# Attention context loaded and used in two column halves; the first half of tile 0's feed-forward input handled in two quarters

**Profiler page.** One profiled execution on the slowest core, in us unless ns is written; L12 is line 12 of the kernel. 1 busy time (PEld: TensorE's weight loads), 2 busy tenths in 40 slices (PEclk: granted clock), 3 DMA queues, 4 the chain that ended last, 5 costly groups with the idle time before them and its releaser, 6 DMA issues.

```text
span 77.7 us, 1341 instructions; the slowest of 8 cores (77.1 to 77.7 us)
## 1 busy us (share of the span) xinstructions
PE 71.3 (92%) x358; PEld 51.6 (66%) x358; DVE 59.4 (76%) x135; ACT 54.5 (70%) x63; POOL 6.6 (8%) x19
## 2 busy tenths in 40 slices
PE   2994999889999799999999999999999999999960
PEld 2982763479858358765556755676768877888850
DVE  0000458975898999999999998899994979894970
ACT  0700046599999499999999999565999699682000
POOL 4000000991040040000000000000000000000000
DMA  0888999999999999499963858997000000000043
GB/s 0 214 197 291 329 289 304 337 337 325 329 363 363 333 333 329 118 282 274 236 245 59 287 211 244 312 202 299 4 0 8 0 4 0 0 0 0 0 149 121
DMA packets 3174, 15.02 MB, mean 193 GB/s; under 512 B 352, under 2 KB 1120, under 8 KB 1632
## 3 DMA queue, kind: packets, MB, share of 16 engines
q1 hardware_dynamic: 2592, 14.29, 58.6%
q10 hardware_dynamic: 576, 0.66, 2.7%
HBM read 14.42 MB, written 0.52 MB: 192 GB/s over the span
## 4 chain that ended last, share of the span: by engine, by line
PE 69%; ACT 11%; DMA 8%; issue 4%; DVE 4%; SPq 0%; ACTq 0%
PE bank L367 38%; PE bank L398 17%; DMA ctxt<-ctx_t 8%; ACT sign L543 5%; PE bank L382 5%; PE bank L416 2%; PE bank L451 2%; PE bank L441 2%; DVE nmax L656 2%; ACT L603 2%; ACT probs L558 2%; PE bank L433 1%; ACT sign L553 1%; PE bank L346 1%; DVE probs L663 1%
## 5 line engine op out<-in xcount | busy, mean ns | idle before, releaser
L543 ACT ACTIVATE sign<-raw 128x2048 fp32r<-128x2048 f32 x12 | 22.6, 1922 | 0.0
L367 PE MATMUL bank<-sign,in_lo 128*128 128x512 f32 x64 | 19.5, 433 | 0.0
L367 PE MATMUL bank<-sign,in_hi 128*128 128x512 bf16 x64 | 16.8, 388 | 0.6 <-ACT in_hi L566 0.6
L367 PEld LDWEIGHTS bank<-sign,in_lo 128*128 128x128 f32 x64 | 12.0, 188 | 3.7
L367 PEld LDWEIGHTS bank<-sign,in_hi 128*128 128x128 f16 x64 | 5.7, 99 | 7.2 <-issue 2.6
L553 ACT ACTIVATE raw<-raw 128x2048 f32<-128x2048 f32 x5 | 9.6, 1923 | 0.0
L651 DVE TENSOR_REDUCE abs_sums<-raw 128x1 f32<-128x2048 f32 x4 | 9.1, 2277 | 0.0
L585 ACT CAST hid_hi<-bank 128x512 fp32r<-128x512 f32 x8 | 4.7, 591 | 5.6 <-PE bank L382 5.6
L398 PE MATMUL bank<-sign,hid_hi 128*128 128x512 f32 x28 | 7.9, 403 | 0.0
L398 PE MATMUL bank<-sign,hid_lo 128*128 128x512 f32 x28 | 7.7, 402 | 0.0
L424 PE MATMUL bank<-warm 128*128 128x128 f32 x28 | 5.6, 364 | 1.5 <-DVE warm L825 1.5
(11 more groups left out here) (79 smaller groups left out, 100.1 us busy)
## 6 DMA issues: line engine op xcount, KB each, us to landing
raw<-w_t SPq DMA_DIRECT2D x12, 1024.0 KB, 12.5
xs<-x_rows SPq DMA_DIRECT2D x1, 512.0 KB, 7.1
xt<-x_cols SPq DMA_DIRECT2D x1, 512.0 KB, 8.3
ctxt<-ctx_t ACTq DMA_DIRECT2D x1, 256.0 KB, 3.6
ctxt<-ctx_t SPq DMA_DIRECT2D x1, 256.0 KB, 6.0
out<-outs SPq DMA_DIRECT2D x2, 128.0 KB, 1.8
out<-outs ACTq DMA_DIRECT2D x2, 128.0 KB, 1.9
wkb<-wk_b SPq DMA_DIRECT2D x1, 129.0 KB, 3.3
```

Source lines behind the costliest of these rows:

```text
L367: mm = nc.tensor.matmul(UP_BANK[u][y][:], (in_hi, in_lo)[part][:, t, k, :], upper_halves(signs) if part == HI else signs, start=(k == 0 an ...
L543: nc.scalar.activation(sign[j][:], raw[j % RING][:], ACT.Sign).then_inc(signed[j], 1)
```

**Old kernel.**

| | before |
|---|---|
| median of 3 runs, us | 80.09 (79.88 to 80.23) |
| the profiled execution's own time, us | 79.28 |
| its span from first to last instruction (slowest core), us | 77.7 (all cores 77.1 to 77.7) |
| granted TensorE clock, all cores | 1.000 |
| PE busy, whole span | 71.3 us (92%) |
| PE busy, 5.2 to 7.6 us | 1.33 of 2.40 |
| PE busy, 7.6 to 26 us | 17.15 of 18.40 |
| PE busy, 26 to 34 us | 7.97 of 8.00 |
| PE busy, 34 to 75 us | 41.00 of 41.00 |
| DVE / ACT busy, whole span | 59.4 / 54.5 us |

**Reference program.**

```python
def _L0_xattn_ref(teacher_logits, teacher_features, Wq, bq, Wk, bk):
    query = jnp.einsum('bnc,dc->bnd', teacher_features, Wq) + bq     # features: 4 x 512 x 256
    key = jnp.einsum('bnc,dc->bnd', teacher_features, Wk) + bk       # d = 128
    energy = jnp.einsum('bnd,bmd->bnm', query, key)                  # 512 x 512 per batch
    attention = jax.nn.softmax(energy, axis=-1)
    return jnp.einsum('bln,bmn->blm', teacher_logits, attention)

def _quant_act(x):                                                   # groups of 64, QB = 127
    s = jnp.clip(jnp.max(jnp.abs(xg), axis=-1, keepdims=True), EPS, None)
    q = jnp.round(jnp.clip(xg * (QB / s), -QB, QB)) * (s / QB)

def _bitlinear(x, w):                                                # weights: sign(w) * mean(|w|)
    return _quant_act(x) @ _quant_weight_1b(w).T

h = jax.nn.silu(_bitlinear(x, w1)) * _bitlinear(x, w2)               # 512 -> 2048
return _bitlinear(h, w3)                                             # 2048 -> 512

x = x + _L0_xattn_ref(_layernorm(x), ctx_1024, Wq, bq, Wk, bk)
x = x + _L0_ffn_ref(_layernorm(x), w1, w2, w3)
```

**Patch.** The context is laid out in memory as two column halves, each with all channels. Both are loaded on ScalarE's queue; Wq moves to SyncE's queue, behind Wk. TensorE computes K of the first column half, Q of the first half, K of the second half, the first 256 columns of energy block 0, Q of the second half, and then the rest of the energies (block 1 in two pieces as well). K is copied out in two halves. In the feed-forward input of tile 0, the first 256 columns are rounded, multiplied back, turned and stored in two quarters of 128 columns; the second half stays whole. Of the two filler products among those of K, one is left, and of the three before the first turn, two.

```diff
 PIECES = [(0, NT - 1), (NT - 1, NT)]
+IN_PIECES = [[(0, 1), (1, 2), (2, 4)], [(0, 2), (2, 4)]]
 HID = 4
...
     x_in = nc.dram_tensor("x_rows", [P, RT, N], F32, kind="ExternalInput").ap()
-    ctx_in = nc.dram_tensor("ctx_t", [CT, P, N], F32, kind="ExternalInput").ap()
+    ctx_in = nc.dram_tensor("ctx_t", [2, P, CT, HALF], F32, kind="ExternalInput").ap()
     xt_in = nc.dram_tensor("x_cols", [P, NT, ROWS], F32, kind="ExternalInput").ap()
...
         wqt = sb("wqt", [P, CT, D], at=early)
-        ctxt = sb("ctxt", [P, CT, N], at=early)
+        ctxt = sb("ctxt", [P, 2, CT, HALF], at=early)
         kt = sb("kt", [P, N], at=early)
...
         bank = [stack.enter_context(nc.psum_tensor(f"bank{i}", [P, CH], F32)) for i in range(8)]
-        K_BANK, Q_BANK = bank[0], [bank[1], bank[2]]
+        K_BANK, Q_BANK = [bank[0], bank[7]], [bank[1], bank[2]]
         ENERGY_BANK = [bank[3], bank[4], bank[5], bank[6]]
...
-        IN_BANK = [[bank[6], bank[5]], [bank[5], bank[6]]]
+        IN_BANK = [[bank[6], bank[2], bank[5]], [bank[5], bank[6]]]
         UP_BANK = [[bank[1], bank[2]], [bank[3], bank[4]], [bank[7], bank[0]], [bank[1], bank[2]], [bank[3], bank[4]],
...
         wk_loaded, wq_loaded, x_loaded, xt_loaded = (sem(n) for n in ("wk_loaded", "wq_loaded", "x_loaded", "xt_loaded"))
-        ctx_loaded = [sem(f"ctx{c}_loaded") for c in range(CT)]
+        ctx_loaded = [sem(f"ctx{h}_loaded") for h in range(2)]
         raw_loaded = [sem(f"raw{s}_loaded") for s in range(RING)]
...
             sp.dma_start(wkb[:], wkb_in).then_inc(wk_loaded, 16)
-            sp.dma_start(ctxt[:, 1, :], ctx_in[1]).then_inc(ctx_loaded[1], 16)
+            sp.dma_start(wqt[:], wq_in).then_inc(wq_loaded, 16)
             sp.dma_start(xs[:], x_in).then_inc(x_loaded, 16)
...
                 elif i == 1:
-                    pe.wait_ge(in_lo_done, 2 * RT)
+                    pe.wait_ge(in_lo_done, len(IN_PIECES[0]) + len(IN_PIECES[1]))
                 else:
...
-            def turn_input(t, h):
-                pe.wait_ge(in_deq_done, 2 * t + h + 1)
-                if t == 0 and h == 0:
+            def turn_input(t, n):
+                pe.wait_ge(in_deq_done, len(IN_PIECES[0]) * t + n + 1)
+                first, last = IN_PIECES[t][n]
+                if t == 0 and n == 0:
                     pe.wait_ge(exp_done, NT)
-                elif t == 0:
+                elif t == 0 and n == 2:
                     pe.wait_ge(x1_ready[0], 2)
-                else:
-                    pe.wait_ge(in_lo_done, 2 - h)
-                for k in range(NT // 2):
-                    col = h * HALF + k * P
-                    mm = nc.tensor.transpose(IN_BANK[t][h][:, k * P:(k + 1) * P], in_deq[:, t, col:col + P], ident[:])
+                elif t == 1:
+                    pe.wait_ge(in_lo_done, len(IN_PIECES[0]))
+                for k in range(first, last):
+                    mm = nc.tensor.transpose(IN_BANK[t][n][:, (k - first) * P:(k - first + 1) * P],
+                                             in_deq[:, t, k * P:(k + 1) * P], ident[:])
                 mm.then_inc(in_turned, 1)
...
                         pe.wait_ge(pt_ready[2 * u + y], 1)
+                        if (u, y) == (0, UP):
+                            pe.wait_ge(in_lo_done, 2)
                     elif u == 2:
...
                 for k in range(first, last):
-                    if k % (NT // 2) == 0:
-                        pe.wait_ge((in_hi_done, in_lo_done)[part], 2 * t + 2 * k // NT + 1)
+                    if k in (lo for lo, _ in IN_PIECES[t]):
+                        piece = [lo for lo, _ in IN_PIECES[t]].index(k)
+                        pe.wait_ge((in_hi_done, in_lo_done)[part], len(IN_PIECES[0]) * t + piece + 1)
                     signs = sign[NCH * y + c][:, k * CH:(k + 1) * CH]
...
-            pe.wait_ge(warm_ready, 1)
-            keep_warm(WARM, bank[7])
...
-            pe.wait_ge(wk_loaded, 16)
-            for c in range(CT):
-                pe.wait_ge(ctx_loaded[c], 16)
-                mm = nc.tensor.matmul(K_BANK[:], wkb[:, c * D:(c + 1) * D], ctxt[:, c, :], start=(c == 0),
-                                      stop=(c == CT - 1))
-                if c == CT - 1:
-                    mm.then_inc(k_done, 1)
-                keep_warm(1, bank[7])
-            pe.wait_ge(wq_loaded, 16)
-            for h in range(2):
+            def keys(h):
                 for c in range(CT):
-                    mm = nc.tensor.matmul(Q_BANK[h][:, 0:HALF], wqt[:, c, :], ctxt[:, c, h * HALF:(h + 1) * HALF],
+                    mm = nc.tensor.matmul(K_BANK[h][:, 0:HALF], wkb[:, c * D:(c + 1) * D], ctxt[:, h, c, :],
+                                          start=(c == 0), stop=(c == CT - 1))
+                mm.then_inc(k_done, 1)
+            def queries(h):
+                for c in range(CT):
+                    mm = nc.tensor.matmul(Q_BANK[h][:, 0:HALF], wqt[:, c, :], ctxt[:, h, c, :],
                                           start=(c == 0), stop=(c == CT - 1))
...
-            pe.wait_ge(k_ready, 1)
-            for i in range(NT):
+            def energies(i, first, last):
                 h, r = divmod(i * P, HALF)
-                if r == 0:
-                    pe.wait_ge(q_ready[h], 1)
-                nc.tensor.matmul(ENERGY_BANK[i][:], qt[:, h, r:r + P], kt[:], start=True,
-                                 stop=True).then_inc(energy_done, 1)
+                pe.wait_ge(q_ready[h], 1)
+                pe.wait_ge(k_ready, last)
+                cols = slice(first * HALF, last * HALF)
+                mm = nc.tensor.matmul(ENERGY_BANK[i][:, cols], qt[:, h, r:r + P], kt[:, cols], start=True, stop=True)
+                if last == 2:
+                    mm.then_inc(energy_done, 1)
+            pe.wait_ge(warm_ready, 1)
+            keep_warm(WARM, ENERGY_BANK[3])
...
+            pe.wait_ge(wk_loaded, 16)
+            pe.wait_ge(ctx_loaded[0], 16)
+            keys(0)
+            keep_warm(1, ENERGY_BANK[3])
+            pe.wait_ge(wq_loaded, 16)
+            queries(0)
+            pe.wait_ge(ctx_loaded[1], 16)
+            keys(1)
+            energies(0, 0, 1)
+            queries(1)
+            energies(0, 1, 2)
+            energies(1, 0, 1)
+            energies(1, 1, 2)
+            energies(2, 0, 2)
+            energies(3, 0, 2)
...
             wide_values(1)
-            keep_warm(3, UP_BANK[0][0])
+            keep_warm(2, UP_BANK[0][0])
             turn_input(0, 0)
-            project(1, GATE, HI, 0, 2)
             turn_input(0, 1)
-            project(0, GATE, HI, 0, 2)
+            project(1, GATE, HI, 0, 1)
+            project(0, GATE, HI, 0, 1)
+            project(1, GATE, HI, 1, 2)
+            turn_input(0, 2)
+            project(0, GATE, HI, 1, 2)
             project(1, UP, HI, 0, 2)
...
-            def store_input_hi(t, h):
-                nc.scalar.copy(half_blocks(in_hi, t, h),
-                               blocks(IN_BANK[t][h][:])[:, 0:NT // 2, :])._wait_ge(in_turned, 2 * t + h + 1).then_inc(in_hi_done, 1)
+            def store_input_hi(t, n):
+                first, last = IN_PIECES[t][n]
+                nc.scalar.copy(in_hi[:, t, first:last, :], blocks(IN_BANK[t][n][:])[:, 0:last - first, :])._wait_ge(
+                    in_turned, len(IN_PIECES[0]) * t + n + 1).then_inc(in_hi_done, 1)
...
-            act.dma_start(ctxt[:, 0, :], ctx_in[0]).then_inc(ctx_loaded[0], 16)
-            act.dma_start(wqt[:], wq_in).then_inc(wq_loaded, 16)
+            for h in range(2):
+                act.dma_start(ctxt[:, h, :, :], ctx_in[h]).then_inc(ctx_loaded[h], 16)
             nc.scalar.activation(first_exp[:], warm[:, 0:1], ACT.Exp)._wait_ge(warm_ready, 1).then_inc(table_ready, 1)
...
             store_input_hi(0, 1)
+            store_input_hi(0, 2)
             take_sign(4)
...
-            def half(ap, h):
-                return grouped(ap)[:, h * G // 2:(h + 1) * G // 2, :]
-            def half_spread(ap, h):
-                return ap[:, h * G // 2:(h + 1) * G // 2].unsqueeze(2).to_broadcast([P, G // 2, GROUP])
-            def round_input(t, h):
-                nc.vector.tensor_tensor(half(in_int[:, t, :], h), half(cen[:, t, :], h), half_spread(in_inv[:, t, :], h),
+            def groups_of(t, n):
+                return slice(IN_PIECES[t][n][0] * G // NT, IN_PIECES[t][n][1] * G // NT)
+            def part_of(ap, gs):
+                return grouped(ap)[:, gs, :]
+            def part_spread(ap, gs):
+                return ap[:, gs].unsqueeze(2).to_broadcast([P, gs.stop - gs.start, GROUP])
+            def round_input(t, n):
+                gs = groups_of(t, n)
+                nc.vector.tensor_tensor(part_of(in_int[:, t, :], gs), part_of(cen[:, t, :], gs), part_spread(in_inv[:, t, :], gs),
                                         ALU.mult)._wait_ge(in_inv_done, t + 1).then_inc(in_int_done, 1)
-            def dequantise_input(t, h):
-                dve.wait_ge(in_int_done, 2 * t + h + 1)
```

(26 more changed lines are left out.)

**Outcome.** About level: a run takes 0.36% less time than it did.

| | before | after |
|---|---|---|
| median, us (20 runs each) | 80.10 | 79.78 |
| ratio of the two | | 0.9964 (0.9947 to 0.9982) |
| the profiled execution's own time, us | 79.28 | 79.52 |
| its span, slowest core, us | 77.7 | 78.0 |

The kernel is 0.29 us faster (80.10 times 0.0036), and the interval excludes zero; about 0.65 us was forecast. All ratios and all means over cores leave out the executions in which a die ran at a lower clock (near 88 us) and the few others more than 1.5% above their kernel's fastest. One profiled execution stands for each kernel, and this time the one of after is the longer. The trace is therefore read for where a lead arises and where it goes, and the times of all executions for how much.

What follows compares the result with a forecast made beforehand. The prediction took TensorE, without gaps from 26.03 us, to bound the kernel through the start of tile 0's products. Head 0.7 us, quarters perhaps 0.1, some given back: net about 0.65, so 79.4 us, range 78.9 to 80.1.

Steps and rivals of the forecast that it cites:

- the attention head: Attention head of the kernel: first row maximum starts between 10.5 and 11.4 us, likeliest near 10.9, against 11.59; gain 0.7 us.
- the quarters: Feed-forward input of tile 0: quarters cut the copy behind them, saving perhaps another 0.1 us, hidden without the head's gain.
- a little given back: VectorE: more small instructions, with its tile 1 input ending at 31.32 us, little before TensorE turns it; no separate size.
- The prediction's first step: TensorE from 26.03 us: no gap to speak of, so the end moves only with the start of tile 0's products.
- 2.7 us of work: Attention head after the second context half lands: six TensorE pieces of 0.43, about 2.6 us, plus 0.1.
- the case in which Wq comes no earlier than the context: Attention head: the first Q half is added to the work after the second context half lands, making 3.55 us.
- lower bound of 10.5 us: First row maximum on VectorE: 7.9 landing plus 0.9, 0.4 and 1.3, the last for statistics after K's copy.
- the things that could slow the context: ScalarE's queue: second context half competes with 512 KB of x, lands near 9 us; about 80.6 us; slower 0.13.

**Why the gain was less than half of the forecast.**

The forecast was 79.4 us, about 0.65 under 80.1: 0.7 from the attention head, 0.1 from the quarters, a little given back. Measured were 79.78 us and a ratio of 0.9964 (0.9947 to 0.9982), so 0.29 us.

**Main cause: the lead at the first product was 0.3 to 0.6 us where 0.8 was forecast, and the weight stream took a part of it back.** With the waits for late weights removed from both kernels, the change was worth 0.41 us of the program's time; with them, 0.29. So two steps of the prediction failed: the 0.7 us for the head, and that nothing behind the first product could take a lead back. How the shortfall divides between them hangs on what is counted. On the mean of the eight cores the waits took 0.33 of 0.49 us, which is clear of the spread of the executions. On the slowest core, which sets the time, they took 0.17 of 0.41, which is not.

**The weight stream.** The prediction's first step was that TensorE has no gap after its first product at 26 us, so that the end moves with that product. But no gap didn't mean that nothing else could bind: in the kernel before, weight chunk 3 had landed only 0.4 to 1.3 us ahead of its use, and for chunk 7 VectorE already waited about 1 us on two cores. VectorE's absolute sums of weight chunks 3, 6 and 7 feed TensorE's scale products, and these chunks land when the stream of 1 MB transfers delivers them; a head that is earlier doesn't bring them earlier. After the change VectorE waited for chunk 3 on seven of eight cores (up to 0.65 us; on none before). Between the slowest core of after and the slowest of before a lead of 0.57 us at the first product had become minus 0.17 some 8.5 us later, at the first product behind the first scale product; between the medians of the cores, 0.27 had become minus 0.12. That the waits cost time was shown with all three sums made to read a chunk that had landed long before: the changed kernel fell to 0.9899 (0.9871 to 0.9927) of the time before, the kernel before with the same edit to 0.9950 (0.9917 to 0.9983). With the sum of chunk 3 alone made so, the mean core gained 0.25 of the 0.51 us that all three brought the changed kernel, and the slowest core nothing (0.9961 against 0.9964); in the one trace of it the slowest core had lost 0.71 us to chunk 7.

**The head gained half of its term at most.** The prediction put the first row maximum near 10.9 us on the slowest core, against 11.59 before. It started at 11.23: 0.36 us gained, not 0.7. Between the medians of the cores it is 0.18 (11.21 to 11.03), and over three traces with the old head and five with the new one 0.23 (11.21 to 11.63 against 11.03 to 11.44), so the overlap is large and the exact size open. Two things stood in the way.

- The prediction let only 2.7 us of work follow the landing of the second context half, and named 3.55 us as the case in which Wq comes no earlier than the context. On the slowest core that case came nearly true: Wq landed at 7.23 us and TensorE began Q's first half at 7.37, while the second context half landed at 7.58 (put at 7.9, so 0.3 too late). Q's first half then stood in front of K's second, and the maximum came 3.65 us after the landing.
- The prediction's lower bound of 10.5 us let the statistics of x follow K's copy, and put the arrival of x itself at nothing; x stood only among the things that could slow the context. On four of the eight cores VectorE stood idle for 0.12 to 0.64 us until the 512 KB of x had landed, at 9.38 to 10.14 us, and the maximum started 1.20 to 1.26 us behind the start of the statistics. In eight traces x landed at 9.06 to 9.95 us, median of the cores, with the old head and the new alike (the earliest is the one trace of before). With 0.1 us to the start of the statistics and 1.2 us for them, the maximum can't start before about 10.4 to 11.2 us at such landings: no order of K and Q alone brings it earlier. An earlier x or a later place for the statistics was not tried.

**The quarters gained more and cost more than said.** They brought 0.20 us between the first row maximum and the first product (14.43 to 14.23 us, median of the cores; 14.23 with the quarters alone too), where 0.1 was said. From there to the last low products of tile 0 the new order took 0.16 us of it back (7.01 against 6.85 us; 7.01 with the quarters alone), a cost that the prediction had looked for on VectorE. VectorE's extra instructions delayed nothing: on the slowest core tile 1's input ended at 30.96 us, 0.36 earlier than before. Alone, the quarters gave 1.0013 (0.9986 to 1.0040) and the context part 0.9995 (0.9971 to 1.0019).

**Why chunk 3 in particular.** This is shown in part only. It landed 4.2 us after chunk 2 instead of 2.6. A 16 KB transfer of instructions that had begun at 24.1 to 25.1 us began at 27.4 to 29.5, while chunk 3 was on its way. It moved with the number of TensorE's instructions ahead of it: with 16 fewer it began at 22 to 23 us, chunk 3 landed 3.2 us after chunk 2, and chunk 4 came 0.8 later instead. The Trainium skill, "Runtime: NRT & Kernel Launch", section "Instruction fetch mechanics", has the instruction memory refilled in 16 KiB blocks over a DMA queue of the sequencer's own; the size agrees with the trace, and so does a queue apart from that of the weights. And the Trainium skill, "DMA: Bandwidth & Descriptors", section "Why a DMA increments its semaphore by 16 and not by 1", has a transfer complete only when each of its engines has written: in the trace of the kernel before 15 of chunk 2's 16 parts had landed by 26.6 us (core 0), and the last came at 27.5. For chunk 3 after the change one late part is not the whole account: the last part was at most 0.73 us behind, and the fifteenth was itself over 0.7 us later than before. With the quarters alone the instruction transfer lay inside chunk 2's, and chunk 3 still landed at 31.09 us, as in the changed kernel. The moment of this transfer didn't set the time either, for the kernel with 16 instructions fewer came out at 0.9989 (0.9960 to 1.0019).

What stays open: what makes the whole stream later or earlier from one execution to the next, how much belongs to chunk 6 and how much to chunk 7, and how large the head's gain is over many executions, since each kernel has one trace.

**What to carry to other kernels.**

An engine without gaps is no proof of slack elsewhere. Before a gain at the front is carried to the end, list each later wait of every engine that feeds the busy one, and subtract from it what doesn't move with the front: here the landing of each weight chunk, for chunk 3 0.4 to 1.3 us ahead of its use. The same list belongs at the front itself: the transfer of x, which the change didn't touch, landed on four cores after VectorE was ready for it. On many cores the slowest sets the time, so a stream that is late on one core in one execution costs the whole program. A single trace of before showed no idle time of TensorE from this, and the kernel before, with its three sums made to read a landed chunk, was still 0.5% faster.

**What the runs showed of the hardware.**

- An instruction transfer of 16 KB takes 0.9 to 1.8 us in the traces, and a weight transfer of 1 MB that it falls into can land late by one of its 16 parts. In the kernel before, chunk 2's last part came 0.8 to 1.2 us behind the fifteenth on all eight cores; after the change, with the instruction transfer elsewhere, 0.01 to 0.35 on seven of them. Its start moved when TensorE's instructions changed: 24.1 to 25.1 us before, 27.4 to 29.5 after, 22.0 to 23.0 with 16 instructions fewer than after.
- TensorE's scale product costs more when it has waited: 0.35 us for its two passes and 0.34 to the next product, against 0.28 and 0.14 when the sums are there in time. On the slowest core the way from the last low products of tile 0 to the first product of the next unit took 1.83 us instead of 1.26, where the profile shows 0.20 as TensorE's wait.
